# A two-layer transformer on one core: the recurrent layer reordered by sequence, and the feed-forward square taken from GpSimd to ScalarE

## What was changed

The recurrent stage works on all three inputs of a sequence at once, in three sequences at different steps. Mixing is done by GpSimd; turning and the norm's weight are one matmul with a diagonal matrix; the sum of squares is a ScalarE square and TensorE products with ones; the scale of keys and values reaches the channels by a broadcast matmul, and the value product of the running sum goes to GpSimd. The output input (`gate` to `out`) has its own steps and banks. Quantising the weights and rotating the keys stand in the feed-forward loop. In that loop ScalarE squares two chunks behind its rectifier. Semaphores of transfers are shared between sequences.

```diff
+            yield ("mix", 0)
+            yield ("square", 0)
+            yield ("mix", 1)
+            yield ("ffn_ln", NB - 1)
+            for b in range(-1, NB + 2):
+                for kind, c in (("most", b + 1), ("wkv1", b), ("out", b - 2), ("small", b + 1), ("scale", b + 1),
+                                ("mix", b + 2), ("wkv2", b), ("gate", b - 1), ("wkv3", b), ("round", b + 1),
+                                ("wkv4", b), ("var_o", b - 1), ("wkv5", b), ("small_o", b - 1), ("scale_o", b - 1),
+                                ("lin", b + 1), ("round_o", b - 1), ("square", b + 2), ("ln_b", b - 2),
+                                ("project", b - 2)):
...
 # TensorE
+                elif kind == "square":
+                    for w in range(3):
+                        pe.wait_ge(S["r_mix"], 3 * b + w + 1)
+                        for t in range(TB):
+                            last = mm(out[:, t * P:(t + 1) * P], m[:, w, t * P:(t + 1) * P], diag[:, w, :])
...
+                            last = mm(out[:, at:at + 1], squares[:, w, t * P:(t + 1) * P], ones[:, 0:1])
...
+                elif kind == "lin":
+                            last = mm(out[:, t * P:(t + 1) * P], k[:, 4, w, t:t + 1].to_broadcast([P, P]), ident)
+                    for w, bank in ((0, 2), (1, 5)):
+                        mm(take(bank, ("r_kf", 2 * b + w + 1)), w_q[:, w, :], x_qf[:, w, :]).then_inc(S["r_lin"], 1)
...
 # ScalarE, feed-forward
                         nc.scalar.activation(fr[:, n % 2, :], ps[:, n % 3, :], ACT.Relu).then_inc(S["f_r"], 1)
+                        if f % 2 == 1:
+                            nc.scalar.activation(fh[:, b % 2, f - 1:f + 1, :], fr[:, :, :], ACT.Square)\
+                                .then_inc(S["f_sq"], 2)
...
 # ScalarE, recurrent
+                elif kind == "square":
+                    nc.scalar.activation(squares[:, :, :], mixed[:, b % 2], ACT.Square).then_inc(S["r_sq"], 1)
+                elif kind == "scale":
+                    for w in range(3):
+                        for t in range(TB):
+                            last = nc.scalar.activation(shifted_q[:, w, t * P:(t + 1) * P],
+                                                        ps[:, w, t * P:(t + 1) * P], ACT.Identity,
+                                                        scale=k[:, 5, w, t:t + 1], bias=consts[:, 2:3])
...
 # VectorE
-                        after(ts(m[:, 1:SEQ], x_f[:, b, 0:SEQ - 1], mix_c[:, w:w + 1], None, ALU.mult))
-                        stt(m, x_f[:, b, :], cols[:, 2 + w:3 + w], m, ALU.mult, ALU.add).then_inc(S["r_mix"], 1)
-                        tt(as_tiles(weighed[:, u, :]), tiles(n % 2), rms, ALU.mult).then_inc(S["r_u"], 1)
+                    nc.vector.tensor_reduce(k[:, 0], ps[:, 0:3, :].rearrange("p w (t c) -> p w t c", t=TB), AX_X,
+                                            ALU.max, apply_absolute_value=True)
...
+                elif kind == "wkv4":
+                    after(tt(arg[:, 0:2, :], ex[:, 2:3, :].to_broadcast([P, 2, SEQ]), state[:, 0:2, 0:SEQ], ALU.mult))
+                    dve.wait_ge(S["r_ev"], 2 * b + 2)
+                    after(tt(arg[:, 0:2, :], arg[:, 0:2, :], ex[:, 3:5, :], ALU.add))
...
 # GpSimd
-                        nc.gpsimd.tensor_tensor(fh[:, b % 2, f, :], fr[:, n % 2, :], fr[:, n % 2, :], ALU.mult)\
-                            .then_inc(S["f_sq"], 1)
+                elif kind == "mix":
+                    for w in range(3):
+                        m = mixed[:, b % 2, w, :]
+                        ts(m[:, 1:SEQ], x_f[:, b, 0:SEQ - 1], mix_c[:, w:w + 1], None, ALU.mult)
+                        after(ts(mix_x[:, :], x_f[:, b, :], cols[:, 2 + w:3 + w], None, ALU.mult))
+                        tt(m, mix_x[:, :], m, ALU.add).then_inc(S["r_mix"], 1)
+                elif kind == "most":
+                    tt(k[:, 2], k[:, 1], consts[:, 1:2].unsqueeze(2).to_broadcast([P, 3, TB]), ALU.pow)\
+                        .then_inc(S["r_is"], 1)
+                elif kind == "wkv1":
+                    tt(ev[:, :], ex[:, 1, :], val_f[:, b % 2, :], ALU.mult).then_inc(S["r_ev"], 1)
+                elif kind == "wkv2":
+                    tt(ex[:, 4, :], ex[:, 3, :], val_f[:, b % 2, :], ALU.mult).then_inc(S["r_ev"], 1)
```

More of the change, by code:

```diff
@@ L71 @@
 AHEAD = 44
-FFN_LN = 1
 EARLY = (58, 68, 84, 114)
@@ L141, in transformer @@
         log_w = sb("log_w", [P, 2])
-        tok = sb("tok", [P, 2, 8, TB])
+        w_half = sb("w_half", [P, 3])
+        diag = sb("diag", [P, 3, P])
+        tok = sb("tok", [P, 2, 6, 3, TB])
+        tok_o = sb("tok_o", [P, 2, 7, TB])
+        gate = sb("gate", [P, 2, SEQ])
+        ev = sb("ev", [P, SEQ])
+        mix_x = sb("mix_x", [P, SEQ])
+        weighed = sb("weighed", [P, SEQ])
+        x_q3 = sb("x_q3", [P, 2, SEQ], BF16)
         arena = sb("arena", [P, 16384])
@@ L224, in transformer @@
[L224 to L228, removed]
-        r1 = arena[:, 9216:16384]
-        arg, ex = (r1[:, 2048 * i:2048 * i + 2048].rearrange("p (i q) -> p i q", i=4) for i in range(2))
@@ L231, in transformer @@
-        alpha, beta, eps = (r1[:, 4096 + 514 * i:4096 + 514 * i + SEQ + 1] for i in range(3))
-        wkv, gate = (r1[:, 5638 + SEQ * i:5638 + SEQ * i + SEQ] for i in range(2))
-        gated = d_t[:, 0:TB, :]
+        fh = r0[:, 0:2 * FC * SEQ].rearrange("p (u f q) -> p u f q", u=2, f=FC)
+        fr = r0[:, 4096:5120].rearrange("p (u q) -> p u q", u=2)
+        fs = r0[:, 5120:6144].rearrange("p (u q) -> p u q", u=2)
+        mixed = arena[:, 0:6 * SEQ].rearrange("p (u w q) -> p u w q", u=2, w=3)
@@ new lines, in transformer @@
+        squares = arena[:, 6 * SEQ:9 * SEQ].rearrange("p (w q) -> p w q", w=3)
+        shifted_q = arena[:, 9 * SEQ:12 * SEQ].rearrange("p (w q) -> p w q", w=3)
+        x_q, x_qf = (r0[:, 4096 + 768 * i:4864 + 768 * i].bitcast(BF16).rearrange("p (w q) -> p w q", w=3)
+                     for i in range(2))
+        squares_o = r0[:, 5632:6144]
+        key_f, val_f = (r0[:, at:at + 2 * SEQ].rearrange("p (u q) -> p u q", u=2) for at in (6144, 7168))
+        r1 = arena[:, 9216:16384]
+        arg = r1[:, 0:4 * SEQ].rearrange("p (i q) -> p i q", i=4)
@@ L234, in transformer @@
+        ex = r1[:, 4 * SEQ:9 * SEQ].rearrange("p (i q) -> p i q", i=5)
+        state = r1[:, 4608:4608 + 3 * 513].rearrange("p (i q) -> p i q", i=3)
+        beta, alpha, eps = (state[:, i, :] for i in range(3))
+        wkv = r1[:, 6147:6147 + SEQ]
+        gated = d_t[:, 3 * TB:4 * TB, :]
         qkv = arena[:, 9216:9216 + NT * 3 * P].rearrange("p (b t c) -> p b t c", b=NB, t=TB)
@@ L371, in recurrent @@
         def recurrent():
[L375 to L395, removed]
+            yield ("mix", 0)
[8 more added lines that the diff above has]
+                                ("project", b - 2)):
+                    if 0 <= c < (NB - 1 if kind == "project" else NB) and (kind, c) not in (("mix", 1), ("square", 0)):
+                        yield (kind, c)
         def unit(u):
@@ L823, in _ @@
                     ln_b(2 * NB + b - 2)
[L824 to L828, removed]
+                if b == 1:
+                    rotated(KEYS)
+            for kind, b in recurrent():
                 if kind == "project":
                     rotated([("q", b, (4, 5))])
-                    continue
-                if kind == "mix":
-                    if w < 3:
-                        pe.wait_ge(S["r_mix"], 3 * b + w + 1)
[L835 to L842, removed]
-                    for t in range(TB):
-                        last = nc.tensor.transpose(out[:, t * P:(t + 1) * P], x_q[:, n % 2, t * P:(t + 1) * P],
-                                                   ident_b[:, :])
[L846 to L851, removed]
-                    for t in range(TB):
[L853 to L860, removed]
@@ L1140, in _ @@
                     nc.scalar.activation(ex[:, 0:2, :], arg[:, 0:2, :], ACT.Exp).then_inc(S["r_exp1"], 1)
-                elif kind == "wkv3":
+                elif kind == "wkv2":
                     act.wait_ge(S["r_arg2"], b + 1)
                     nc.scalar.activation(ex[:, 2:4, :], arg[:, 2:4, :], ACT.Exp).then_inc(S["r_exp2"], 1)
+                elif kind == "gate":
+                    k = tok_o[:, b % 2]
+                    act.wait_ge(S["z_gate"], b + 1)
+                    for t in range(TB):
+                        last = nc.scalar.activation(squares_o[:, t * P:(t + 1) * P], gated[:, t, :], ACT.Square,
+                                                    accum_out=k[:, 0, t:t + 1])
+                    last.then_inc(S["z_sq"], 1)
+                elif kind == "scale_o":
+                    k = tok_o[:, b % 2]
+                    act.wait_ge(S["z_r2"], b + 1)
+                    for t in range(TB):
+                        w3 = weighed[:, t * P:(t + 1) * P]
+                        last = nc.scalar.activation(w3, w3, ACT.Identity, scale=k[:, 6, t:t + 1],
+                                                    bias=consts[:, 2:3])
```

(160 more changed lines are left out.)

276 lines of the change are left out of this document (126 added, 150 removed).

## The program it belongs to

```python
# feed-forward: squared rectifier, then a count of spikes
h = square(relu(x @ W_fc.T)); y = h @ W_proj.T; x = layernorm(x + spikes(y) / 5)

# recurrent attention
def bit_linear(x, w, rms_w):
    xn = x * rsqrt(mean(x * x) + 1e-8) * rms_w
    return act_quant(xn) @ weight_quant(w).T     # 8-bit steps per token, weights of -1, 0, 1
shifted = x one token later
k, v, r = (bit_linear(x * mix + shifted * (1 - mix), w, rms_w) for key, value, receptance)
for each token:                                   # alpha, beta, eps carry over
    tau = max(u + k, eps)
    out = (exp(eps - tau) * alpha + exp(u + k - tau) * v) / (exp(eps - tau) * beta + exp(u + k - tau))
    eps_n = max(eps + w_log, k)
    alpha = exp(eps + w_log - eps_n) * alpha + exp(k - eps_n) * v     # beta: with 1 for v
x = layernorm(x + bit_linear(sigmoid(r) * out, w_output, rms_output))
```

## The kernel as it stood

| | before |
|---|---|
| median of 3 runs | 930.96 us (926.72 to 932.15) |
| the profiled execution, and its span | 926.87 us, 925.1 us |
| TensorE busy (matmul) | 586.7 us, 63% |
| VectorE busy | 570.2 us, 62% |
| ScalarE busy | 436.9 us, 47% |
| GpSimd busy | 220.8 us, 24% |

### Its profile

How to read it: one execution, slowest core, us unless ns; L and a number is a source line. 1 busy time by engine, 2 the same in 40 slices (tenths; PEclk the granted TensorE clock), 3 DMA queues, 4 the chain that set the end, 5 groups by cost and what they waited for, 6 DMA issues and landing times.

```text
span 925.1 us, 10525 instructions
## 1 busy us (share of the span) xinstructions
PE 586.7 (63%) x3604; PEld 303.9 (33%) x3604; DVE 570.2 (62%) x1201; ACT 436.9 (47%) x792; POOL 220.8 (24%) x317
## 2 busy tenths in 40 slices
PE   3689888788666987686233133325564763569993
PEld 1112122122214665445122132113232331546651
DVE  1688778789346773236788979756343446924643
ACT  1037677767764665443164363422432641125653
POOL 4303040101033441054333323211000001720222
PEclk8569999999976998889555555555877995759996
DMA  3621321212012200000030000202102000000000
GB/s 108 244 98 20 52 46 33 38 22 27 2 17 29 24 2 1 1 0 1 10 11 1 0 1 10 24 0 37 27 13 35 3 0 0 1 1 1 1 23 23
DMA packets 23845, 22.87 MB, mean 25 GB/s; under 512 B 7520, under 2 KB 23016, under 8 KB 23536
## 3 DMA queue, kind: packets, MB, share of 16 engines
q1 hardware_dynamic: 22592, 21.21, 12.2%
q10 hardware_dynamic: 1200, 0.98, 0.4%
HBM read 7.21 MB, written 1.05 MB: 9 GB/s over the span
## 4 chain that ended last, share of the span: by engine, by line
PE 37%; DVE 31%; ACT 14%; issue 8%; POOL 5%; ACTq 2%; DMA 2%; SPq 0%; DVEq 0%; POOLq 0%
PE ps L582 28%; DVE max_t L1258 6%; PE ps L589 5%; ACT x_t L921 3%; PE ps L706 3%; ACT arena L1002 3%; ACTq L457 2%; DVE ln_st L1202 2%; DVE arena L1501 1%; DVE x_mx L1239 1%; DMA q_st<-max_p 1%; POOL arena L1631 1%; DVE arena L1353 1%; DVE arena L1518 1%; DVE arena L1232 1%
## 5 line engine op out<-in xcount | busy, mean ns | idle before, releaser
L1258 DVE TENSOR_REDUCE max_t<-ps 128x1 f32<-128x512 f32 x256 | 159.5, 683 | 45.9 <-PE ps L582 44.4
L582 PE MATMUL ps<-arena,q_st 48*128 48x512 bf16 (+1 forms) x512 | 114.2, 339 | 62.0 <-issue 21.9
L1002 ACT ACTIVATE arena<-ps 128x1024 f32<-128x1024 f32 x128 | 124.7, 1024 | 44.1 <-PE ps L582 43.5
L582 PE MATMUL ps<-arena,v_aug 128*32 128x512 f32 (+1 forms) x768 | 109.8, 645 | 14.8 <-ACT o_f L1064 10.3
L582 PE MATMUL ps<-q_st,arena 51*128 51x512 bf16 (+1 forms) x320 | 98.5, 411 | 12.5 <-ACT arena L1002 8.1
L582 PEld LDWEIGHTS ps<-arena,q_st 48*128 48x128 bf16 (+1 forms) x512 | 36.6, 110 | 156.2 <-DVE max_t L1258 82.0
L582 PE MATMUL ps<-mats,arena 128*128 128x128 f32 x544 | 77.4, 297 | 14.2 <-POOL arena L1719 12.4
L1622 POOL TENSOR_TENSOR ln_rs<-ln_mv,consts 128x4 f32<-128x4 f32 x32 | 7.5, 233 | 296.4 <-DVE ln_mv L1205 296.4
L582 PEld LDWEIGHTS ps<-mats,arena 128*128 128x128 f32 x544 | 70.0, 206 | 24.6 <-DVE arena L1312 12.6
L589 PE MATMUL ps<-mats,x_t 128*128 128x128 f32 x80 | 18.4, 371 | 69.3 <-ACT x_t L921 69.3
L1058 ACT ACTIVATE arena<-ps 77x1024 f32<-77x1024 f32 x32 | 32.4, 1019 | 50.4 <-PE ps L582 50.4
(11 more groups left out here) (212 smaller groups left out, 1110.9 us busy)
## 6 DMA issues: line engine op xcount, KB each, us to landing
q_st<-parts SPq DMA_DIRECT2D x48, 128.0 KB
mats<-in_mats SPq DMA_DIRECT2D x1, 2688.0 KB, 14.0
q_st<-parts SPq DMA_DIRECT2D x36, 64.0 KB
arena<-parts SPq DMA_DIRECT2D x36, 64.0 KB
x_t<-in_x_t SPq DMA_DIRECT2D x1, 1024.0 KB
out_x<-x_t SPq DMA_DIRECT2D x16, 64.0 KB, 1.6
rows<-in_rows SPq DMA_DIRECT2D x1, 960.0 KB
x_f<-in_x_f SPq DMA_DIRECT2D x1, 768.0 KB, 5.9
```

Of the source, the lines that this page charges most:

```text
L582: return nc.tensor.matmul(out, lhs, rhs, start=start, stop=stop, **k)
L1002: nc.scalar.activation(e_buf[:, r % 4, j:j + 2, :], ps[:, j:j + 2, :], ACT.Exp, scale=SCALE)\
L1258: nc.vector.tensor_reduce(max_t[:, u % 2, t, at:at + 1], ps[:, banks[0], :], AX_X, ALU.max, negate=True).then_inc(S["a_max"], 1)
```

## Timing with the edit

Change in run time: +5.1%.

The changed kernel took 978.69 us (median of 4 runs, 976.3 to 981.79) beside 931.56 us of the kernel before (926.72 to 935.51): a ratio of 1.051, 95% interval 1.0449 to 1.0572. It is slower by 47 us. The profiled execution took 981.79 us, its span is 980.0 us.

A forecast was written before the change was run, and what follows sets the result against it. The prediction took VectorE's own work and the waits built into its instruction order to bound the recurrent stage. Its sum was 931 - 13.7 - 17.2 + 8 = 908 us, 8 in 10 between 886 and 930.

The forecast's parts named there:

- VectorE bounds the recurrent stage: In the recurrent stage VectorE sets the time, busy 30.77 of 35 us in the window from 503 to 538 us.
- Taking the mixes and the norm's multiply from VectorE gains 17 us: Recurrent stage: weighted sums (9.0 us) go to GpSimd, the norm's weight multiply (8.2 us) into TensorE's diagonal matrix; about 17 us saved.
- Quantising and key rotation move into the room of the feed-forward stage, 13.7 us: Weight quantising and key rotation, between last feed-forward normalisation and first mix, move into the feed-forward stage; about 13.7 us saved.
- Filling and draining give back 8 us: Recurrent stage: all three inputs of a sequence must be prepared before its first scan; 8 us lost.
- ScalarE's twelve scalings in a row: Before a sequence's first scan, ScalarE's 128-wide scalings at 493 ns each, twelve in a row, take 5.9 us.
- ScalarE's double squares cost what GpSimd's squares did: Feed-forward stage: ScalarE's two double squares cost about as much as GpSimd's four squares (4.03 us); counted as zero.
- The other side: First mix and two in the loop: slow GpSimd mixing delays VectorE's output step, about 28 us back, 936 us; slower: chance 0.12.
- the nine operations: Wide GpSimd operations per mix: 18 us at 2.04 us each beside a busy VectorE, instead of 9 at 1.0 alone.

## Afterwards

### Why the prediction was wrong

The kernel became 5% slower where 2.5% faster was forecast, 978.69 us instead of 908. The main cause is the mixing on GpSimd: with it alone put back on VectorE the kernel took 945.3 us, 33 us less. A second cause, which the prediction did not see, is the query projection at the end of each turn: with it alone moved to the middle of the next turn the kernel took 962.25 us, 16 us less. With both it took 929.94 us, level with the kernel before. That is still not the forecast: a kernel that keeps its mixes on VectorE would by the prediction's own terms take 931 - 13.7 - 8.2 + 8 = 917 us.

- *VectorE bounds the recurrent stage.* It fits the kernel before, where VectorE was busy 133 of 168 us of the stage, and it is the wrong thing to conclude from for the kernel after. Once GpSimd held the first link of every sequence, GpSimd and the waits bounded it: VectorE was busy 18.79 of 37 us between the first two scans.
- *Taking the mixes and the norm's multiply from VectorE gains 17 us.* This is the step that failed. The sum took off what VectorE no longer did and priced what GpSimd now did at nothing on the path. The mixing cost VectorE 1.2 us per input and costs GpSimd 4.4 us in the first six inputs (two multiplies at 1.6 us and an addition at 1.26) and 4.9 on average, 58.4 us in all. These six stood ahead of the power (the inverse root of the mean square) that the first sequence's scaling needs: 28 us of queue, half of it for the second sequence. Moving just the second sequence's mix behind that power gave 11 us back. The other half lies inside the loop: VectorE waited 20.5 us there for a product that GpSimd had queued behind a mix, and with the mixing on VectorE the way from the first scan to the last was 15.3 us shorter. VectorE did lose work, 570.2 to 538.0 us busy in the changed kernel. What that is worth in time is not shown: with mixing on VectorE and the projection moved, the way from the first scan to the last is 87.4 us instead of 106.2, but the stretches ahead of and behind it are together 19.6 us longer, so part of the gain may be work that the new order moved out of the middle.
- *Quantising and key rotation move into the room of the feed-forward stage, 13.7 us.* They left the place between the stages, but the feed-forward stage grew from 47.7 to 58.0 us, so about 3 us remain. ScalarE and TensorE had idle time as well; the order of their lists was in the way. The keys' casts stand in ScalarE's list ahead of the next rectifier, so ScalarE stood idle for 10.74 us until VectorE had rotated the keys, and TensorE 7.07 us until the next chunk was rectified. This is read from the trace; no run moved the keys alone.
- *Filling and draining give back 8 us.* Too little. With both causes undone the stretch up to the first scan is still 6.0 us longer than before, though about 3 us were saved inside it, and the stretch after the last scan 13.6 us longer (60.2 against 46.6). That uses up the 18.8 us won between the scans, which is why that kernel is level with the one before and not faster. Of the term itself, ScalarE's twelve scalings in a row were 4.3 us, not 5.9.
- *ScalarE's double squares cost what GpSimd's squares did.* Right as far as the runs tell: with the square alone back on GpSimd the ratio to the kernel before was 1.0481, against 1.051, and the feed-forward stage took 58.6 us, against 58.0; a difference of a few us in the whole time would not show.
- *The other side: GpSimd's wide operations take twice as long beside VectorE, and a mix ahead of the product that VectorE's output step waits for gives back 28 us.* That mechanism was the one that happened, but it stood in 0.12 of the chances; the mixing measured 33 us, and the projection came on top. Its price of a lone operation was the square of one tile, 1.0 us on GpSimd; multiplying one tile by a column, two of the three operations of a mix, took 1.6 us with VectorE idle. So the nine operations were 13 us even alone, where 9 was reckoned, and 17 us in the loop, close to the 18 it gave. The opening of the Trainium skill's page "GPSIMD Engine Reference" calls this engine the wrong choice for ordinary elementwise arithmetic, VectorE being roughly 2 times faster; this case's traces go further, 4.4 us against 1.2 for one input, partly because VectorE does multiply and add in one instruction.

### What to carry to other kernels

An operation taken from the busiest engine is priced on the engine that gets it, by that operation's own duration there, and by what stands behind it in that engine's list; a mix that is "off the critical engine" but first in every sequence's chain is on the path. Where every engine runs one list in one order, a step placed at the end of a turn makes each engine wait for the whole relay of that step (normalise, turn, copy, project), however much other work there is; put its parts where their inputs are already there. And idle time on one engine is room for a step only if the step does not, on the other engines it uses, stand in their lists ahead of work that could go on; this last point is read from the trace and was not tried by a run.

### What the runs showed of the hardware that was not expected

GpSimd's multiply of a tile by a column (128 x 511, f32) took 1.59 us with VectorE idle, longer than its addition of two tiles (1.26 us). On VectorE the same multiply took 0.48 us, and a product of two tiles 0.69. The Trainium skill, "GPSIMD Engine Reference", section "4.1 Engine selection", has it the other way, two-input operations about 2 times slower than VectorE's and one-input ones roughly at line rate. The first agrees here, 1.26 against 0.69 us; the second does not, 1.59 against 0.48 us, and the measurement decides. Beside a busy VectorE the multiplies took up to 3.56 us in the changed kernel's loop.

With mixing on VectorE, one multiply lasted 3.01 us instead of 0.48 and ended 0.3 us after GpSimd's zeroing of 128 x 4096 elements (456.58 to 460.09 us); the multiply-add that ran when the zeroing began kept its 0.75 us:

```profile
456.63 0.75 DVE L1505 SCALAR_TENSOR_TENSOR arena<-x_f,cols,arena 128x512 f32<-128x512 f32 x1
...
457.36 3.01 DVE L1504 TENSOR_SCALAR arena<-x_f,mix_c 128x511 f32<-128x511 f32 x1
460.40 0.75 DVE L1505 SCALAR_TENSOR_TENSOR arena<-x_f,cols,arena 128x512 f32<-128x512 f32 x1
```

The Trainium skill's page "SBUF — State Buffer", section "Who interferes with whom", describes this: a multiply by a column can take both port pairs and then waits for GpSimd's whole instruction, while one with two inputs is held up only by an instruction of GpSimd that reads. Both rows agree with it. In the kernel before the same zeroing made one of VectorE's quantising steps (128 x 128) last 3.54 us instead of 0.23, inside the 13.7 us that the prediction meant to save.
